# Value weights times beta moved to ScalarE, and two transposed splits moved ahead of the first value eviction

## The edit

ScalarE, which makes the high part of each value weight piece, now also writes that piece times beta to a tile of its own right behind it. GpSimd no longer multiplies the value pieces; it adds the four products in three additions. The sum for the query bias, made later, is done as before. On VectorE, in the first sequence, `zt_lo` of row tile 2 is made between the eviction of keys and that of values of row tile 0, and `zt_lo` of tile 3 ahead of `products` of tile 0; both came behind these before.

```diff
-        beta_sum = [full[:, 1, :], bout_bc[:]]
+        beta_sum = bout_bc[:]
+        beta_v = [full[:, 1, :], kvb[:, 1, 0, :], kvb[:, 1, 1, :], part[:]]
...
-            def sum_beta(part, n):
-
-                arrived, raw = (v_piece_in[n], v_raw[n]) if part == 0 else (piece_in[n], res[:, n, :])
-                pool.wait_ge(arrived, 16 * (part + 1))
+            def add_beta_v(n):
+
+                pool.wait_ge(beta_v_set, n + 1)
+                if n > 1:
+                    pool.wait_ge(beta_v_summed, n - 1)
+                nc.gpsimd.tensor_tensor(beta_v[0], beta_v[0], beta_v[n], ALU.add).then_inc(beta_v_summed, 1)
...
-            for n in range(K):
-                sum_beta(0, n)
+            for n in range(1, K):
+                add_beta_v(n)
...
+            def beta_value(n):
+
+                act.wait_ge(v_piece_in[n], 16)
+                nc.scalar.activation(beta_v[n], v_raw[n], ACT.Copy, scale=beta_c[:, n:n + 1]).then_inc(beta_v_set, 1)
...
             for n in range(K, 2 * K):
                 piece(n)
+                beta_value(n - K)
...
-            def biased(base, r):
+            def biased(base, r, outputs=(0, 1)):
 
                 landed(base, count[0])
-                for j, dst in enumerate((kb, vb)):
+                for j in outputs:
+                    dst = (kb, vb)[j]
...
                     for r in range(R):
-                        if r == 1:
+                        if r == 0:
+                            biased(base, 0, (0,))
                             transposed_lo(2, banks[4])
+                            biased(base, 0, (1,))
                             transposed_lo(3, banks[5])
-                        biased(base, r)
+                        else:
+                            biased(base, r)
                         if r:
                             accumulate(base, b, r - 1)
                         products(base, b, r, 0, True)
...
             def beta_value():
 
+                pe.wait_ge(beta_v_summed, K - 1)
+                mm(banks[7][:], ones, beta_v[0], start=True, stop=True).then_inc(beta_v_mm, 1)
```

More of the change, by code:

```diff
@@ L205, in attention_ffn_kernel @@
         beta_summed = sem("beta_summed")
+        beta_v_set = sem("beta_v_set")
+        beta_v_summed = sem("beta_v_summed")
         beta_v_mm = sem("beta_v_mm")
@@ L461, in late_split @@
                 if n < K:
-                    pool.wait_ge(beta_summed, K + (n + 1))
+                    pool.wait_ge(beta_summed, n + 1)
                     pool.wait_ge(split_step, n + 1)
@@ L466, in late_split, with sum_beta_q @@
                 nc.gpsimd.tensor_tensor(lo, raw, hi.bitcast(F32), ALU.subtract).then_inc(wq_set if n < K else wout_set, 1)
-            def sum_beta(part, n):
-                arrived, raw = (v_piece_in[n], v_raw[n]) if part == 0 else (piece_in[n], res[:, n, :])
-                pool.wait_ge(arrived, 16 * (part + 1))
+            def add_beta_v(n):
[3 more added lines that the diff above has]
+                nc.gpsimd.tensor_tensor(beta_v[0], beta_v[0], beta_v[n], ALU.add).then_inc(beta_v_summed, 1)
+            def sum_beta_q(n):
+                raw = res[:, n, :]
+                pool.wait_ge(piece_in[n], 16 * 2)
                 if n == 0:
-                    nc.gpsimd.tensor_scalar(beta_sum[part], raw, beta_c[:, 0:1], 1.0, ALU.mult,
+                    nc.gpsimd.tensor_scalar(beta_sum, raw, beta_c[:, 0:1], 1.0, ALU.mult,
                                             ALU.mult).then_inc(beta_summed, 1)
                 else:
-                    pool.wait_ge(beta_summed, part * K + n)
+                    pool.wait_ge(beta_summed, n)
                     link(nc.gpsimd.tensor_scalar(beta_prod, raw, beta_c[:, n:n + 1], 1.0, ALU.mult, ALU.mult))
-                    nc.gpsimd.tensor_tensor(beta_sum[part], beta_sum[part], beta_prod, ALU.add).then_inc(beta_summed, 1)
+                    nc.gpsimd.tensor_tensor(beta_sum, beta_sum, beta_prod, ALU.add).then_inc(beta_summed, 1)
             def turn(b, n, first):
@@ L530, in _ @@
             for n in range(K):
-                sum_beta(1, n)
+                sum_beta_q(n)
             for n in range(2 * K):
@@ L1161, in beta_value, with bias_query @@
             def beta_value():
+                pe.wait_ge(beta_v_summed, K - 1)
+                mm(banks[7][:], ones, beta_v[0], start=True, stop=True).then_inc(beta_v_mm, 1)
+            def bias_query():
                 pe.wait_ge(beta_summed, K)
-                mm(banks[7][:], ones, beta_sum[0], start=True, stop=True).then_inc(beta_v_mm, 1)
-            def bias_query():
-                pe.wait_ge(beta_summed, 2 * K)
                 pe.wait_ge(bias_kv_set, 2)
                 for q in range(K):
-                    last = mm(banks[7][:, 8 + q:9 + q], beta_sum[1][:, q * P:(q + 1) * P], half_c[:, 2:3],
+                    last = mm(banks[7][:, 8 + q:9 + q], beta_sum[:, q * P:(q + 1) * P], half_c[:, 2:3],
                               start=True, stop=True)
```

## The program it belongs to

```python
def _L0_attn_ref(X, W_in, b_in, W_out, b_out, gamma, beta):
    Xn = _layernorm(X, gamma, beta)        # ... * gamma + beta
    QKV = Xn @ W_in + b_in
    Q, K, V = jnp.split(QKV, 3, axis=-1)
    K = _rotary(K, ROT_DIM)
    V = _rotary(V, ROT_DIM)
    A = jnp.sum(_cos_sim(K) * _cos_sim(V), axis=-2)
    A = (1.0 - IDENTITY_WEIGHT) * A + IDENTITY_WEIGHT
    Y = A[:, None, :] * Q
    return Y @ W_out + b_out + X

def _L0_ffn_ref(x, up_weight, down_weight, up_scale, down_scale, output_scale):
    hidden = relu(x @ sign(up_weight).T * up_scale)
    return hidden @ sign(down_weight).T * down_scale * output_scale

xn = _layernorm(x)
x = x + _L0_attn_ref(xn, ...) + _L0_ffn_ref(xn, ...)
```

## Where the time went without the edit

| | before |
|---|---|
| median of 3 runs (lowest to highest) | 832.91 us (832.45 to 834.14) |
| the profiled execution | 832.83 us |
| its span | 831.0 us |
| granted TensorE clock, mean | 0.995 |
| busy: PE, DVE, ACT, POOL | 98%, 71%, 38%, 19% |
| 0 to 22 us: PE, DVE, ACT, POOL busy | 15.77, 16.78, 8.20, 11.17 us |
| 22 to 38 us: PE, DVE, ACT, POOL busy | 14.37, 14.93, 9.17, 6.21 us |
| 38 to 70 us: PE busy | 32.00 us of 32 |
| 70 to 110 us: PE busy | 35.92 us of 40 |

### Profiler output for the unedited kernel

One profiled execution on the slowest core, in us unless ns is written; L12 is line 12 of the kernel. 1 busy time (PEld: TensorE's weight loads), 2 busy tenths in 40 slices (PEclk: granted clock), 3 DMA queues, 4 the chain that ended last, 5 costly groups with the idle time before them and its releaser, 6 DMA issues.

```text
span 831.0 us, 11671 instructions
## 1 busy us (share of the span) xinstructions
PE 815.5 (98%) x3598; PEld 669.5 (81%) x3598; DVE 592.2 (71%) x1084; ACT 318.7 (38%) x599; POOL 160.4 (19%) x170
## 2 busy tenths in 40 slices
PE   7999899999999999999999999999999999999998
PEld 4788678888888888888888888888888888888886
DVE  7898997856776676866859568694686856777423
ACT  3576341433424334433324334243341533424332
POOL 5369031200121020300204002130021200121000
PEclk9999899999999999999999999999999999999999
DMA  8587914466136541365332652426514465124511
GB/s 282 178 307 226 365 66 152 124 174 172 51 114 179 151 149 55 117 190 167 101 126 76 189 166 74 151 76 189 168 46 151 117 174 174 44 72 127 141 37 50
DMA packets 64438, 117.85 MB, mean 142 GB/s; under 512 B 8096, under 2 KB 8224, under 8 KB 64416
## 3 DMA queue, kind: packets, MB, share of 16 engines
q1 hardware_dynamic: 64416, 117.58, 45.1%
HBM read 100.74 MB, written 16.81 MB: 141 GB/s over the span
## 4 chain that ended last, share of the span: by engine, by line
PE 92%; DVE 6%; DMA 1%; issue 1%; SPq 0%; ACT 0%; DVEq 0%; ACTq 0%
PE bank L1259 14%; PE bank L1260 14%; PE bank L1273 13%; PE bank L1274 13%; PE bank L1144 7%; PE bank L1145 7%; PE bank L1146 7%; PE bank L1199 5%; PE bank L1200 5%; PE bank L1201 5%; DVE win_lo L800 1%; PE bank L1281 1%; DMA xz<-in_x_cols 1%; DVE xz L782 1%; DVE res L956 0%
## 5 line engine op out<-in xcount | busy, mean ns | idle before, releaser
L1259 PE MATMUL bank<-zt_hi,up_ring 128*128 128x512 f32 x512 | 200.2, 391 | 0.0
L1260 PE MATMUL bank<-zt_lo,up_ring 128*128 128x512 f32 x512 | 199.4, 389 | 0.0
L1273 PE MATMUL bank<-down_ring,hid_hi 128*128 128x512 f32 x480 | 188.4, 393 | 4.1 <-DVE hid_lo L947 4.1
L1274 PE MATMUL bank<-down_ring,hid_lo 128*128 128x512 f32 x480 | 188.0, 392 | 0.0
L947 DVE TENSOR_TENSOR hid_lo<-full,hid_hi 128x512 fp32r<-128x512 f32 x128 | 94.9, 746 | 119.4 <-ACT hid_hi L625 119.4
L624 ACT ACTIVATE full<-bank,uscale_c 128x512 f32<-128x512 f32 x128 | 88.1, 688 | 229.9 <-PE bank L1260 229.3
L1259 PEld LDWEIGHTS bank<-zt_hi,up_ring 128*128 128x128 f32 x512 | 96.1, 188 | 19.8
L1260 PEld LDWEIGHTS bank<-zt_lo,up_ring 128*128 128x128 f32 x512 | 96.1, 188 | 19.8
L1273 PEld LDWEIGHTS bank<-down_ring,hid_hi 128*128 128x128 f32 x480 | 90.6, 189 | 25.4 <-DVE hid_lo L947 6.0
L1274 PEld LDWEIGHTS bank<-down_ring,hid_lo 128*128 128x128 f32 x480 | 90.8, 189 | 18.6
L611 ACT ACTIVATE junk<-kvb 128x512 bf16<-128x512 f32 x64 | 40.4, 631 | 162.4 <-DVE kvb L822 156.6
(11 more groups left out here) (166 smaller groups left out, 1347.6 us busy)
## 6 DMA issues: line engine op xcount, KB each, us to landing
up_ring<-sign_store SPq DMA_DIRECT2D x112, 256.0 KB, 2.6
down_ring<-sign_store SPq DMA_DIRECT2D x112, 256.0 KB, 2.6
res<-in_x SPq DMA_DIRECT2D x8, 1024.0 KB, 7.2
out<-res SPq DMA_DIRECT2D x32, 256.0 KB, 2.0
xz<-in_x_cols SPq DMA_DIRECT2D x6, 1024.0 KB, 5.5
xz<-in_up SPq DMA_DIRECT2D x16, 256.0 KB, 4.2
xz<-in_down SPq DMA_DIRECT2D x16, 256.0 KB, 4.6
sign_store<-up_ring SPq DMA_DIRECT2D x16, 256.0 KB, 4.8
```

The lines of the kernel that those rows point to most:

```text
L1259: mm(bank[:], sign[:, k, :], zt_hi[:, k, :], start=(k == 0), stop=False)
L1260: last = mm(bank[:], sign[:, k, :], zt_lo[:, k, :], start=False, stop=(k == K - 1))
L1273: mm(banks[r][:], hid_hi[:, c % HID_SLOTS, s], sign, start=(c == 0), stop=False)
L1274: last = mm(banks[r][:], hid_lo[:, c % HID_SLOTS, s], sign, start=False, stop=(c == H - 1))
```

## A guess before measuring

TensorE was taken to bound the kernel where the change acts, except for two holes waiting for VectorE. Winning about 0.8 and 0.9 us, together 1.7, of which 1.4 reaches the end, gave 831.5 us, 8 times in 10 between 830.6 and 832.7.

## Timing with the edit

The kernel needs nearly the same time, 0.16% less.

Against the kernel before on the same chips (12 runs each) the kernel with the change took 832.25 us (831.18 to 833.50) and the kernel before 833.62 us: a ratio of 0.9984, 95% interval 0.9977 to 0.9992. That is 1.37 us off, by that interval 0.7 to 1.9 us. The 832.91 us on which the prediction rested was the median of the first three of those runs of before.

What follows compares the result with a forecast made beforehand.

Steps and rivals of the forecast that it cites:

- First hole: TensorE's 0.9 us wait ahead of the transposes of tiles 2 and 3, for VectorE's normalisation; about 0.8 us won.
- Second hole: TensorE's 0.7 us wait ahead of the keys of tile 2, for zt_lo; closes, near 0.9 us with restart.
- That the shift reaches the end mostly whole: From 38 to 82 us TensorE's waits chain, so 1.4 of its 1.7 us reaches the next sequence's loads and the end.
- The strongest way to a slower kernel: ScalarE's four extra copies delay the low value weights past 18.5 us, later loads shift badly: about a microsecond lost, 833.9 us.

## Review

### Why the prediction was nearly right

The forecast was 831.5 us, 1.4 us faster, between 830.6 and 832.7 us. Measured were 832.25 us against 833.62, 1.37 us or a ratio of 0.9984 (0.9977 to 0.9992): the sum held, and two of its terms were off. That it came so close is in part luck. The 832.25 us lie 0.75 us above the forecast, as the kernel before took 833.62 us over 12 runs and not the 832.91 us of the first three, and in the two profiled executions the kernel after was 0.6 us shorter by the spans, and 1.0 us from TensorE's first product on.

**Main cause.** The gain comes first from taking the multiplications by beta off GpSimd, where they held VectorE up. With only that half of the change the kernel had a ratio of 0.9991 (0.9982 to 1.0000); with only the new order on VectorE it had 1.0000 (0.9991 to 1.0009), and again 1.0002 (0.9993 to 1.0011) in a second version of it, with one repeated wait of VectorE taken out. That version took 834.55 us, and the whole change with the same wait taken out 832.77 us in the same rounds: 1.78 us less, where the two differ only in which engine multiplies by beta. In the traces TensorE went from its first product to the transposes of row tiles 2 and 3 in 16.68, 17.70 and 16.63 us in the three kernels with GpSimd multiplying, and in 15.98, 15.95, 15.95 and 16.14 us in the four with ScalarE multiplying and GpSimd adding: 1.0 us between the means. These are single traces, and a part of that is not GpSimd's, as said below.

**First hole: the mechanism was right, the size was off twice.** The prediction took 0.8 us of the 0.9 us that TensorE waited for the normalisation, by four low parts of the value weights done at 17.7 instead of 18.5 us. They were done at 18.2 us, the third and fourth beside additions (1.43 and 1.78 us); the four took 4.81 us together against 5.08, and 0.6 us of the wait stayed. What it missed is that the multiplications also delayed VectorE ahead of those four: two low parts of the key weights took 1.76 us before and 1.41 us after, and from the first normalisation to the first low part of the values it was 4.46 us before and 4.13 after. The two, 0.27 and 0.33 us, make 0.60 of the 0.70 us that TensorE won up to the transposes in the trace, close to the 0.8 us of the prediction by another route; the remaining 0.1 us was won ahead of the first normalisation.

Not all of the 0.33 us is GpSimd's: behind those two low parts VectorE also needs the high parts of the transposed rows (`zt_hi`), which come behind TensorE's first eight transposes. The change does not touch these, and they took 1.48 us in the trace of before and 1.11 us in that of after. In a kernel with GpSimd's three additions left out as well (the bias of the values then lacks three of its four pieces) they took 1.37 us, VectorE idled 0.22 us for the high part, and the stretch took 4.41 us although the two low parts took 1.41 us. How the 0.33 us divide between GpSimd and TensorE was not told apart.

In that same kernel the wait for the normalisation vanished and the ratio was 0.9971 (0.9960 to 0.9982), so by the trace the additions are the rest of that hole; against the whole change with one wait taken out, in the same rounds, that is 0.6 us (832.16 against 832.77), with intervals that overlap. With ScalarE's copies times beta put behind all four high parts, the low parts ended at 15.5 us and the wait was still 0.7 us: the additions moved onto the small operations of the statistics.

The Trainium skill's page "SBUF — State Buffer", section "Who interferes with whom", says that an instruction of VectorE with two inputs in SBUF and one of GpSimd that reads SBUF take an exclusive lock on a shared pair of ports, so that the later one waits for the whole of the other, while one with a single such input does not contend unless it runs in a mode that uses both ports. The traces agree: an operation on 128x2 values that takes 0.15 us took 1.26 us beside an addition and ended with it, and two batch norm statistics, which have one input, took 1.27 to 1.29 us with and without an addition beside them. One input did not protect every operation: with the new order alone the first normalisation of two tiles, with one input, took 1.38 us instead of 1.00 beside a multiplication on GpSimd. Whether it ran in such a mode no run here shows.

**Second hole: right in size.** The prediction closed the 0.7 us ahead of the keys of tile 2, 0.9 us with its restart. The wait is gone in every kernel with the new order, and the stretch from the transposes to the query bias fell from 48.24 us to 47.25 with the whole change, 47.31 with the new order alone and 47.32 us with the copies times beta behind the high parts; with only the multiplications moved it stayed at 48.24 us.

**That the shift reaches the end mostly whole: too simple.** The prediction took 1.4 of 1.7 us, since VectorE would follow only in part. At the query bias TensorE was 1.26 us earlier although the weights had come 0.43 us later, which is the full 1.7 us. Further on two things took some back. The next sequence's columns came 19.40 us after the query bias instead of 19.05, and this stretch lay between 18.88 and 20.17 us over the eight traces, whatever the kernel, so one trace of each can't say how much of it belongs to the change. VectorE waited there for a load: it was issued 1.36 us earlier than before (83.97 against 85.33 us), but used 5.3 us after its issue instead of 4.9, and between 4.8 and 5.4 us over the eight traces. And a hole of 0.47 us on VectorE at 93.8 us, not in the trace before, cost 0.37 us; it was in all four traces with the new order as it stands. When one repeated wait was taken out it was gone there, one of its size stood at 28 us, and the ratio was 0.9984 again; what makes it was not shown. The strongest way to a slower kernel, low parts held up past 18.5 us by the extra copies on ScalarE, did not come about: in the kernel without the additions they cost VectorE 0.75 us of idling and TensorE nothing.

**Open.** By its trace the new order alone should win some 0.6 us (0.93 less 0.37), a ratio of 0.9993. That is inside both of its intervals, but both medians say nothing was won, while the whole change is 0.6 us ahead of the kernel with only the multiplications moved (0.9984 against 0.9991, with intervals that overlap). Whether the order pays only together with the other half was not told apart.

### What to carry to other kernels

Where VectorE feeds TensorE, moving work off GpSimd can pay though GpSimd is idle most of the time: look for VectorE operations with two inputs in SBUF that last longer than their like, and see whether GpSimd is busy beside them. Moving the GpSimd work in time only chooses which operation pays; here a 0.15 us operation paid 1.1 us. Before calling a hole worth its length, check what stands between it and the end: here 0.7 of 1.7 us was taken back in the trace, by a load that took longer to land and by a hole on VectorE behind it.

### What the runs showed of the hardware that was not expected

The granted clock at the end of the first sequence differed from execution to execution. TensorE's windows (length, busy time and matmuls, granted clock, DMA share, GB/s) in the kernel after, then in the kernel with only the new order on VectorE and one repeated wait taken out:

```profile
95.00:100.00 5.00, 2.12 (x8) 1.00 1.05 404
100.00:105.00 5.00, 3.71 (x11) 0.75 0.96 353
105.00:110.00 5.00, 5.00 (x21) 0.91 0.45 164
```

```profile
95.00:100.00 5.00, 2.94 (x13) 1.00 1.05 401
100.00:105.00 5.00, 3.12 (x14) 1.00 0.93 343
105.00:110.00 5.00, 5.00 (x24) 1.00 0.56 212
```

Both had waited for VectorE in between, 2.4 and 2.1 us at the longest, and only the first was granted half the clock for a while. Likewise a wait of 2.3 us near 118 us was followed by seven matmuls at the half level in the kernel with only the multiplications moved (0.84 granted from 115 to 120 us), and by none in two other kernels with a wait as long (1.00). From the last low part of the queries to the end that kernel took 1.05 us longer than the kernel before, more than either half of the change wins in the traces (0.73 and 0.93 us), though its VectorE was on time (121.07 us for the last low part, 121.00 before).
